# Graph network on one core: who copies the edge products out of PSUM, and when they are squared

### Which function is being tuned?

```python
npj = relu(layer_norm(node_feats @ Wp + bp, gp, betap))               # 20 values a node
kron = einsum('ea,ek->eak', npj[src], npj[dst]).reshape(En, -1)
kron = relu(layer_norm(kron @ Wk + bk, gk, betak))                    # 256 values an edge
kron_feat = segment_sum(kron, dst, num_segments=Vn)
he = concatenate([node_feats[dst], node_feats[src]], axis=1)
logits = relu(he @ We + be)
a = exp(logits - m[dst]) / denom[dst]                                 # softmax over a node's edges
context = relu(segment_sum(hv[src] * a, dst, num_segments=Vn))
```

### What does the change do?

ScalarE copies tiles 1 and 3 of a quad, VectorE tiles 0 and 2. A copy waits for the product alone. ScalarE's square reads the copy in SBUF in place of the product in PSUM, and waits for the copy; its places in ScalarE's order move.

```diff
-GD = G - 1
+BY_ACT = (1, 3)
+BY_DVE = tuple(j for j in range(G) if j not in BY_ACT)
+GD, GA = len(BY_DVE), len(BY_ACT)
...
             def square(q, j):
...
-                act.wait_ge(e_h, t + 1)
+                if j in BY_DVE:
+                    act.wait_ge(e_hg, g * (ST * GD) + (s * GD + BY_DVE.index(j) + 1))
+                else:
+                    act.wait_ge(e_hga, g * (ST * GA) + (s * GA + BY_ACT.index(j) + 1))
                 past(act, e_sq, t - 1)
                 if i == 0:
                     past(act, e_sd, g - 1)
-                nc.scalar.activation(junk[:, i % 2, 0:D], ps[:, bank_of(i), 1:HC], ACT.Square, scale=1.0 / 16,
+                nc.scalar.activation(junk[:, i % 2, 0:D], hgb[:, u % 2, i, 1:HC], ACT.Square, scale=1.0 / 16,
                                      accum_out=var[:, u % 2, i:i + 1]).then_inc(e_sq, 1)
 
-            def copied(q):
+            def copied(q, j):
                 g, u, s = q
-                i = s * G + GD
+                i = s * G + j
+                act.wait_ge(e_h, g * SG + (i + 1))
                 past(act, e_pk, (g - 2) * SG + (i + 1))
                 nc.scalar.activation(hgb[:, u % 2, i, 0:HC], ps[:, bank_of(i), 0:HC], ACT.Copy).then_inc(e_hga, 1)
...
                         if turned is not None:
                             evacuate(turned)
-                            square(turned, 0)
                         continue
                     g, u, s = main
                     one, two = earlier(it, main, 1), earlier(it, main, 2)
+                    copied(main, 1)
                     evacuate(turned)
-                    square(main, 1)
+                    square(main, 0)
...
-                    square(main, 2)
+                    square(main, 1)
                     if s == 1 and two is not None:
                         slot_exponentials(two[0], two[1] % 2)
+                    copied(main, 3)
                     if s == 2 and one is not None:
                         exponentials(one[0], one[1] % 2)
+                    square(main, 2)
                     square(main, 3)
-                    square(turned, 0)
-                    copied(main)
...
             def copied(q, j):
                 g, u, s = q
                 i = s * G + j
-                dve.wait_ge(e_sq, g * SG + (i + 1))
+                dve.wait_ge(e_h, g * SG + (i + 1))
...
                     copied(main, 0)
-                    copied(main, 1)
...
-                if r < GD:
-                    past(pe, e_hg, g * (ST * GD) + (quads * GD + r + 1))
+                if r in BY_DVE:
+                    past(pe, e_hg, g * (ST * GD) + (quads * GD + BY_DVE.index(r) + 1))
                 else:
-                    past(pe, e_hga, g * ST + (quads + 1))
+                    past(pe, e_hga, g * (ST * GA) + (quads * GA + BY_ACT.index(r) + 1))
```

More of the change, by code:

```diff
@@ L1575, in all_copied @@
                 dve.wait_ge(e_hg, (g + 1) * (ST * GD))
-                dve.wait_ge(e_hga, (g + 1) * ST)
+                dve.wait_ge(e_hga, (g + 1) * (ST * GA))
             def logits(g, u):
```

### What does the profiler show before the change?

How to read it: one execution, slowest core, us unless ns; L and a number is a source line. 1 busy time by engine, 2 the same in 40 slices (tenths; PEclk the granted TensorE clock), 3 DMA queues, 4 the chain that set the end, 5 groups by cost and what they waited for, 6 DMA issues and landing times.

```text
span 8481.9 us, 164788 instructions
## 1 busy us (share of the span) xinstructions
PE 5999.0 (71%) x30417; PEld 3879.9 (46%) x30418; DVE 5458.2 (64%) x18468; ACT 3678.6 (43%) x10878; POOL 5374.7 (63%) x4486
## 2 busy tenths in 40 slices
PE   5056666666666666577777777777777777777998
PEld 4044444444444444333344444444444444444444
DVE  8454444454444454355568778878787878776777
ACT  4022222222222222233356666666666666664333
POOL 0078888888888888722177777777777777774000
PEclk9566666666666666666689999999999999999988
DMA  3377777777777777677688887878887888776100
GB/s 138 68 101 102 104 103 103 103 105 103 104 104 104 103 105 103 92 269 276 268 218 222 217 216 218 219 211 219 216 219 214 218 216 216 219 211 173 42 19 18
DMA packets 1305699, 1331.04 MB, mean 157 GB/s; under 512 B 395583, under 2 KB 1175205, under 8 KB 1290425
## 3 DMA queue, kind: packets, MB, share of 16 engines
q0 software_dynamic: 370640, 628.26, 39.6%
q1 hardware_dynamic: 929504, 671.42, 29.5%
q10 hardware_dynamic: 5124, 27.73, 0.8%
HBM read 885.57 MB, written 441.17 MB: 156 GB/s over the span
## 4 chain that ended last, share of the span: by engine, by line
PE 30%; issue 23%; DVE 18%; DMA 9%; POOL 9%; ACT 8%; DVEq 1%; SPq 1%; ACTq 1%; POOLq 0%; PEldq 0%
POOL lane_dram L814 8%; PE ps L1972 7%; DMA lane_dram<-arena_e,idxq 6%; PE ps L1801 4%; PE ps L1871 4%; ACT junk L1036 3%; PE ps L1990 3%; DVE arena_e L1636 3%; DVE arena_e L1572 3%; PE ps L1981 3%; PE ps L1865 2%; ACT L1057 1%; DMA m_dram<-arena_e 1%; PE ps L1885 1%; PE ps L2025 1%
## 5 line engine op out<-in xcount | busy, mean ns | idle before, releaser
L870 POOL DMA_INDIRECT arena_n<-tab_dram,idxs x2624 | 2559.4, 975 | 983.3 <-issue 683.8
L814 POOL DMA_INDIRECT lane_dram<-arena_e,idxq x1616 | 2607.5, 1614 | 525.6 <-issue 419.5
L1972 PE MATMUL ps<-arena_n 126*128 126x257 f32 x5234 | 1687.1, 416 | 688.0 <-DVE arena_e L1572 678.0
L1871 PE MATMUL ps<-arena_n,arena_r 128*128 x3232 | 1358.9, 593 | 355.0 <-ACT arena_r L954 355.0
L1972 PEld LDWEIGHTS ps<-arena_n 126*128 126x128 f32 x5234 | 859.1, 194 | 1188.6 <-DVE arena_e L1572 1073.5
L1871 PEld LDWEIGHTS ps<-arena_n,arena_r 128*128 128x128 f32 x3232 | 931.5, 302 | 640.6 <-issue 452.7
L1865 PE MATMUL ps<-oh 128*128 128x128 f32 x3232 | 646.6, 362 | 754.7 <-DVE oh L1380 727.1
L1572 DVE COPY arena_e<-ps 128x257 f32<-128x257 f32 x1962 | 801.1, 421 | 494.9 <-ACT junk L1036 494.5
L1036 ACT ACTIVATE junk<-ps 128x256 f32<-128x256 f32 x2617 | 985.6, 382 | 300.0 <-PE ps L1972 299.1
L1636 DVE SCALAR_TENSOR_TENSOR arena_e<-arena_e,rstd,ps 128x256 f32<-128x256 f32 x2608 | 1075.6, 475 | 31.5 <-issue 22.0
L958 ACT ACTIVATE arena_e<-ps 128x256 f32<-128x256 f32 x1616 | 621.1, 384 | 1006.7 <-PE ps L1871 988.8
(11 more groups left out here) (316 smaller groups left out, 7576.1 us busy)
## 6 DMA issues: line engine op xcount, KB each, us to landing
arena_n<-m_dram SPq DMA_DIRECT2D x2624, 126.5 KB
arena_e<-src_dram SPq DMA_DIRECT2D x1616, 64.0 KB
m_dram<-arena_e SPq DMA_DIRECT2D x49, 1413.5 KB, 4.8
m_dram<-arena_e SPq DMA_DIRECT2D x49, 1285.0 KB, 4.5
arena_n<-tab_dram,idxs POOLq DMA_INDIRECT x2624
hist_dram<-arena_r SPq DMA_DIRECT2D x163, 253.0 KB
arena_n<-rec_dram SPq DMA_DIRECT2D x1616, 2.0 KB
lane_dram<-arena_e,idxq POOLq DMA_INDIRECT x1616
```

The costliest lines, as they stand in the source:

```text
L814: nc.gpsimd.indirect_dma_start(out=lane_dram, in_=msgs[:, u, j, :], in_offset=None, out_offset=bass.IndirectOffsetOnAxis(ap=idxq[:, u, j:j ...
L870: nc.gpsimd.indirect_dma_start(out=feat[:, u, i, :], out_offset=None, in_=tab_dram, in_offset=bass.IndirectOffsetOnAxis(ap=idxs[:, u, i:i ...
L1871: mm(ps[:, 2 + j, 0:D], oh_t[:, q, j * P:(j + 1) * P], at(x_all, nt[u * G + j], D, MSG), start=True, stop=True).then_inc(m_x, 1)
L1972: mm(ps[:, bank_of(i), 0:HC], prods_t[0:KM, s % 2, j * P:(j + 1) * P], m_ring[0:KM, i, :], start=True, stop=True).then_inc(e_h, 1)
```

### How long did it take before?

| what | value |
|---|---|
| median of three runs | 8480.65 us |
| the profiled execution, its span | 8483.37 us, 8481.9 us |
| busy: TensorE, VectorE, ScalarE, GpSimd | 5999.0, 5458.2, 3678.6, 5374.7 us |
| gathers of the edge loop (2624) with the idle time before them | 2559.4 + 983.3 us |
| granted TensorE clock, mean | 0.811 |

### What was expected?

The prediction took the ring of product, square and copy as the bound before, GpSimd's gathers after: 8480.65 - 104 = 8377 us as the floor, about 8388 us with some stalls left, between 8360 and 8460.

### What happened to the run time?

Run time went down by 1.6%.

The changed kernel takes 8347.78 us, the median of four runs (8346.74 to 8349.02). Against the kernel before, run beside it (8485.7 us, the median of four runs), the ratio is 0.9839, with a 95% interval from 0.9822 to 0.9856: some 137 us less. The profiled executions differ by 8481.9 - 8347.5 = 134.4 us.

The account below looks back on a forecast made before the run.

Parts of the forecast that it names:

- a ring that set the pace: Edge loop: TensorE's products waited 628.9 us for VectorE's copies, copies 457.5 for ScalarE's squares, squares 276.9 for products.
- VectorE's relief: Edge loop: VectorE loses 656 copies of 421 ns, 276 us of work; ScalarE gains 255 us.
- GpSimd's pace: Edge loop: after the change VectorE waits for gathers, and GpSimd's tile-by-tile gathering sets the end.
- The pace that was forecast: GpSimd in the edge loop: about 1.26 us a tile, with a median gather of 946 ns and 311 ns between two.
- 104 us as all that GpSimd can give back: GpSimd's gathers: 264 held for buffers, 186.1 us; at 311 ns each they still take 82 us, leaving 104 us.
- Some stalls left: Whole kernel: nearly all of the 104 us gained, with some stalls left, giving about 8388 us against 8377.
- the floor: Whole kernel's time if all 104 us are gained: 8480.65 - 104 = 8377 us.
- The way to slower: ScalarE's copies held behind squares waiting for VectorE: about 8610 us; chance 0.13 for slower by over 0.2%.
- The 0.2 us a quad: Edge loop: extra time per quad of four products if ScalarE held its copies, times 656, giving about 8610 us.

### Why was the prediction right in its direction and wrong in its size?

The prediction was 8388 us, between 8360 and 8460, with 0.79 on faster; 8347.78 us was measured, 12 us below the range. The main cause of the gain is that a PSUM bank no longer waits for a square. With the order of copy and square changed alone, VectorE still copying three products of four, the kernel took 8340.77 us, 0.9837 of the kernel before (0.9821 to 0.9853), against 0.9839 (0.9822 to 0.9856) for the whole change. The size of the gain is set by GpSimd, whose gathers become the bound.

- **Copies that waited for squares, and products that waited for copies, made a ring that set the pace: right.** When half of the gathers were left out of the kernel before, it took 8454.71 us: some 27 us less for half of the loop's gathers, with VectorE's copies still waiting 479.6 us for squares (494.5 in the full kernel). In the changed kernel those waits are gone, and the copies wait 69.0 us for products.

- **VectorE's relief, 656 copies of 421 ns, was counted as part of the help: wrong.** With the copies split two and two but each still behind its square, the kernel took 8530.77 us, 0.6% more than before. VectorE waited 627.5 us for squares, on a third fewer copies, and products now waited 235.3 us for ScalarE's copies too. With the squares already out of the way, the split made no difference that one run can show (8244.12 us with it, 8250.69 without, both with half of the gathers left out, on two chips).

- **The gain ends at GpSimd's pace: right.** After the change 2488 of 2624 gathers follow their predecessor with nothing to wait for, the mean gap being 759.1/2488 = 0.305 us, and after one wait of 55 us at the start no gather waits longer than 0.3 us. VectorE waits 164.2 us for gathers, where it waited 21.5. The new ring could do more: with half of the gathers left out the changed kernel took 8244.12 us. The pace that was forecast, about 1.26 us a tile, was put together from medians; measured it is 3371.6/2623 = 1.285 us, as some gathers take up to 1.5 us. The sum for the time did not use it.

- **104 us as all that GpSimd can give back (its waits for buffers, 186.1 us, less a bare gap for each of the 264 gathers held): the step that failed, mis-sized twice.** First, the waits were summed from 4100 to 7500 us, while the last gather starts at 7729.2 us. Over the whole loop 283 gathers stand under these waits, with 201.9 us; at 0.305 us each they would take 86.3, which leaves 115.6. The 2200 gaps that are put down to no wait ("issue") also held 683.8 - 2200 x 0.305 = 12.8 us of waiting (the longest was 1.7 us, after the change it is 0.3). That is 128 us, the fall of the idle time from 983.3 to 855.4; the gathers themselves took 13.1 us more (2572.5 against 2559.4; why is not known), and from the first gather to the last 115.2 us were saved. Second, the sum had only GpSimd's gaps in it and put what comes behind the last gather at nothing. With the ring as the slower one, GpSimd ran ahead as far as its buffers allow, and from the start of its last gather to the last context sum 45.7 us went by; with GpSimd as the slower one it is 20.7 us. The other traces agree: 23.5 us with the order alone, which GpSimd bounds as well, and 45.0 to 55.2 us in the four kernels that the ring bounds (the split alone, and the three with half of the gathers left out). These 25.0 us come on top. 115.2 + 25.0 = 140.2, less 5.8 us of small losses at the start and in the last stage, is the measured 134.4 us of the two profiles.

- **"Some stalls left", 11 us above the floor: wrong.** None is left; every gather after that first wait follows within the bare gap. Of the 40 us between 8388 and 8347.78 the backlog behind the last gather is the largest part (25.0 us); the gathers' stretch (115.2 against 104) and these stalls are 11 us each.

- **The way to slower, ScalarE holding its copies behind squares that wait for VectorE: it did not come to pass.** The 0.2 us a quad with which it was priced stand in no run. ScalarE does wait, 249.6 us of squares for VectorE's copies, and its squares take 412 ns from SBUF where they took 382 from PSUM. But of the 434.4 us that TensorE stood idle ahead of these products 417.1 are put down to VectorE's copies and next to nothing to ScalarE's: a square frees no bank any more. What does still hang on the squares are the standard deviations, which VectorE wants at the start of the next group: it waits 177.0 us for them, a wait that the kernel before did not have. With GpSimd as the bound it costs nothing that shows here; what it takes from the new ring was not measured.

### What carries over to other kernels?

Ask of each reader of a scarce buffer whether it has to come before the buffer is free: copy first, and let everything else read the copy; here that paid although the second read was dearer (412 ns against 382). When a slow ring holds back a producer, the bound for the gain is found from the producer's bare pace, by its mean and not its median, times its count over the whole loop, and besides it from the backlog that the ring still has to drain behind the last item. Relieving an engine that waits, rather than works, was worth nothing by itself here and cost 0.6%.

### What did the runs show of the hardware that was not expected?

A GpSimd gather of 128 rows has a row of 0.949 us by median and 0.980 by mean in the changed kernel, but no two follow at that pace: ahead of the next one stands a gap of 0.305 us (759.1/2488 in the changed kernel, 724.1/2376 with the order of copy and square changed alone), so that one gather takes 1.285 us. Between 6500 and 7000 us of the changed kernel GpSimd is busy 381.05 us of 500 and still the engine whose pace sets the loop, while VectorE shows 386.70 and TensorE 403.84. The Trainium skill, "Perfetto Trace Analysis", section "Identifying the Most-Contended Engine", takes the highest occupancy for the most contended engine, and calls occupancy a fair measure of the distance to the limit for Vector, Scalar and GpSimd. Here the two differ, and the measurement decides: 76% busy was this engine's limit with these gathers, since the gap is not in the busy time.

The row of a gather is not the time in which its rows arrive. In the kernel before with half of the gathers left out, the profile matches issue and landing (us, min/median/max):

```profile
DMA to landing us min/median/max: 2.7/2.9/6.1
```

The median is three times the row's 0.95 us. The Trainium skill, "Perfetto Trace Analysis", section "DMA Instruction — SWDGE (GPSIMD)", says that such a row ends when the descriptors are written and not when the data has moved; with this the trace agrees.

ScalarE's square of 128 x 256 took 382 ns from PSUM and 412 ns from SBUF, while reading out its accumulator took 205 ns before and 194 after. The rest of the loop changed with it, so the source of the data need not be the only reason.
